# Moving the last Newton steps, a GpSimd subtraction, a queue of copies and the expert identity in a one-core language-model block

## The chip, the cores and the metric

The kernel runs on one core of a Trainium2 chip. The metric is the device time of one execution in microseconds (us), taken as the median of the runs shown. One further execution was recorded by the hardware profiler; all rows below come from it.

The engines are called PE (matrix multiply; its weight loads have a row of their own, PEld), DVE (VectorE), ACT (ScalarE), POOL (GpSimd) and SP (SyncE, which here only starts DMA transfers; SPq is its queue). Each engine works through its own list of instructions in order, and semaphores tie the lists together.

## The reference, cut to what matters

Eight sequences of 512 tokens go through an embedding, one causal attention block with 16 heads of 16, and a layer in which each token takes one of eight experts.

```
h = one_hot(x, 8000) @ tok_weight                     # [8, 512, 256], a row gather
q, k, v = split(layernorm(h) @ W_qkv.T)               # 16 heads of 16, rotary turn on q and k
h = h + (softmax(causal(q k^T / 4)) v) @ W_o.T
n = layernorm(h)
e = argmax(n @ gate_w.T)                              # one expert per token
h = h + n + n @ expert_w[e]
```

## The kernel before, in words

Everything stays in on-chip memory, and the eight sequences are taken one after the other as **bodies**: body s does the attention of sequence s, prepares the q and k of sequence f = s + 1, normalizes the embeddings of sequence n = s + 2 and finishes the residual, gate and routing of sequence b = s - 1. Flags `first` and `last` mark bodies 0 and 7. After body 7 an end part runs the experts over 39 tiles of 128 rows that were sorted by expert in device memory.

A body is 44 steps, t = 0 to 43, four groups of four heads (g = t // 11) with eleven units each. Every engine has a hand-written loop over t, and the number in an `if t == ...` decides where in that engine's list an instruction stands. Nothing reorders it. At each t the PE does one unit of pass 2 (scores transposed, read by the exponential), one unit of pass 1 (scores from which DVE takes the row maxima) that belongs 18 units ahead, and now and then something else: the PV products of a group (`pv`), a projection, a transposition.

Exactness comes from splitting. The turned q and k (`qk`, fp32) are cut into three bf16 parts: `high_part` on ACT (t = 7 for q, 14 for k) copies to bf16, `rest` on POOL subtracts it, `middle_part` on ACT (t = 11 and 18) copies the rest, `low_part` on POOL subtracts that. Here the index 0 stands for q and 1 for k. The parts are then copied by DMA into a stacked layout, `stack(engine, f, half, part, t)`, where `half` is the half of the heads: half 0 needs 24 copies and is read by the pass 1 unit at t = 26, half 1 needs 24 and is read four steps into the next body. The maxima of a group are split in the same way on DVE (`split_max`, four small instructions; at t = 3, 14, 25, 36), transposed on the PE (`turn_max`), copied by ACT into `mrow` (`max_row`) and written by SP into rows of the stacked q (`max_rows`); pass 2 of the group begins with a wait for that row.

The layer norm of sequence n (`front_norm`) is done on DVE in numbered pieces between the maxima: 0 to 3 statistics, 4 aggregation, 5 and 6 the start value of the inverse root, 7, 8 and 9 one Newton round each (three instructions on 128x4 numbers, L709, L711, L714), 10 the shift (L719).

At t = 14 POOL first waits for `m_rdy`, the end of `split_max` at t = 14, and only then runs its next large instruction. `divide` on DVE (t = 18) makes the attention output of group 0, and the PE's projection `tokens_by(bT, wo, 1, ...)` at t = 20 waits for it, since both use one bank.

```python
                        if t == 14:
                            pool.wait_ge(m_rdy.sem, m_rdy.at(s, 3))
                            low_part(f, 0)
                        if t == 16:
                            rest(f, 1)
```

`add_identity` on POOL adds 1 to the diagonal of the expert matrices in body 0; `mask_unit` (L448) zeroes the part above the diagonal of each exponential before `pv` may use it.

Of the kernel before, what the change touches and what calls it, by code (L numbers as in the profile page):

```python
# [34 lines left out]
P = 128  # L35
# [44 lines left out]
def tower(nc, x, weight, w_qk, w_v, w_o, w_gate, w_exp, rope, ident, identb, mask, tables, out):  # L80
# [31 lines left out]
    with ExitStack() as ctx:  # L112
# [200 lines left out]
        def _(sp):  # L313
# [34 lines left out]
            def body(s, first, last):  # L348
                f, b = s.plus(1), s.plus(-1)
                max_rows(s, 1)  # L350
                if last:
                    sp.wait_ge(pad_set.sem, 1)
                    pads(0, E // 2)
                if not last:
                    if s2_ps.due(s, 0):
                        sp.wait_ge(s2_ps.sem, s2_ps.at(s, 0))
                    stack(sp, f, 0, 0, 0)
                    stack(sp, f, 0, 1, 0)
                    stack(sp, f, 0, 0, 1)
                max_rows(s, 2)  # L360
                if last:
                    pads(E // 2, E + 1)
                if not last:
                    stack(sp, f, 0, 2, 0)
                    stack(sp, f, 0, 1, 1)
                    stack(sp, f, 0, 2, 1)
                    stack(sp, f, 1, 0, 0)
                max_rows(s, 3)
                if not last:
                    for part, t in ((1, 0), (2, 0), (0, 1), (1, 1), (2, 1)):  # L370
                        stack(sp, f, 1, part, t)
                    max_rows(f, 0)
                if not first:
                    sp.wait_ge(routed.sem, routed.at(b, 16 * T))
                    sp.sem_inc(xr_free.sem, 1)
# [26 lines left out]
        def _(pool):  # L402
# [46 lines left out]
                                        pattern=[[0, U2[k][2]], [1, P]],  # L449
                                        channel_multiplier=-1).then_inc(masked.sem, 1)  # L450

            def add_identity(c):

                pool.wait_ge(experts_in.sem, 16)
                diagonal = we[:, c, :, c * P:(c + 1) * P]
                nc.gpsimd.tensor_tensor(diagonal, diagonal, idf[:, :].unsqueeze(1).to_broadcast([P, E, P]),
                                        ALU.add).then_inc(we_rdy.sem, 1)

            def route(k, i):
# [17 lines left out]
            def body(s, first, last):  # L477
                f, b, n = s.plus(1), s.plus(-1), s.plus(2)
                for t in range(A2):
                    mask_unit(s, t // N2, t % N2)  # L480
                    if not last:
                        if t == 24 and n.c + 1 < B:
                            gather_start(n.plus(1))
                        if 25 <= t < 25 + T and n.c + 1 < B:
                            gather(n.plus(1), t - 25)
                        if t in (5, 6):
                            rope_sum(f, 0, t - 5)
                        if t == 8:
                            rest(f, 0)
                        if t in (10, 11):  # L490
                            rope_sum(f, 1, t - 10)
                        if t == 14:
                            pool.wait_ge(m_rdy.sem, m_rdy.at(s, 3))
                            low_part(f, 0)
                        if t == 16:
                            rest(f, 1)
                        if t == 19:
                            low_part(f, 1)
                    if first and t in (29, 31):
                        add_identity(t // 31)  # L500
                    if not first:
                        if t in ((31, 32, 34, 35) if last else (40, 41, 42, 43)):
                            route(b, (31, 32, 34, 35).index(t) if last else t - 40)
# [22 lines left out]
        def _(act):  # L526
# [95 lines left out]
            def body(s, first, last):  # L622
                f, n = s.plus(1), s.plus(2)
                for t in range(A2):
                    g, k = t // N2, t % N2
                    exp_unit(s, g, k)
                    if k == 3 and not (first and g == 0):
                        out_T(s if g else s.plus(-1), (g - 1) % G)
                    if t in (6, 17, 27 if last else 28):
                        max_row(s, g + 1, (M1, M0, M1 if last else M0)[g])  # L630
                    if not last:
                        if t == 7:
                            high_part(f, 0)
                        if t == 11:
                            middle_part(f, 0)
                        if t == 14:
                            high_part(f, 1)
                        if t == 18:
                            middle_part(f, 1)
                        if t in (26, 31):  # L640
                            v_half(s, t // 31)
                        if t == 38:
                            max_row(f, 0, M1)
                        if 20 <= t < 20 + T and n.c < B:
                            front_apply(n, t - 20)
                        if 32 <= t < 32 + T and not first:
                            apply_norm(1, s.plus(-1), h2, xn2, xn2_rdy, t - 32)
                        if t in (42, 43) and n.c < B:
                            xT(n, t - 42)
                    if t == 33 and last:  # L650
                        attn_T(s.plus(1), 0)
                    if not first:
                        if t in ((8, 9) if last else (13, 15)):
                            attn_T(s, t % 8 if last else t // 15)

            def tile_T(n):
                act.wait_ge(xi_ps.sem, n + 1)
# [16 lines left out]
        def _(dve):  # L674
# [238 lines left out]
            def body(s, first, last):  # L913
                f, b, n = s.plus(1), s.plus(-1), s.plus(2)
                for t in range(A1):
                    if not last or t + LEAD < A1:
                        maximum(*ahead(s, t))
                    if t % N1 == 3 and not (last and t // N1 == G - 1):
                        split_max(*ahead(s, t)[0:2])
                    if not last:  # L920
                        if t in (1, 4):
                            products(f, 0, t // 4, misc(t // 4))
                        if t in (6, 9):
                            products(f, 1, t // 9, misc((2, 4)[t // 9]))
                        for piece in {0: (0, 1), 2: (2,), 3: (3,), 5: (4,), 7: (5, 6, 7), 13: (8,),
                                      17: (9, 10)}.get(t, ()):
                            if n.c < B:
                                front_norm(n, piece)
                    if not first:
# [172 lines left out]
        def _(pe):  # L1102
# [188 lines left out]
            def body(s, first, last):  # L1291
                f, b, n = s.plus(1), s.plus(-1), s.plus(2)
                for t in range(A2):
# [89 lines left out]
                    if t in (25, 26) and not last:  # L1383
# [3 lines left out]
                        else:  # L1387
                            pe.wait_ge(h2_rdy.sem, h2_rdy.at(b, 2))
                        tokens_by(xnT, wv, t - 25, v_ps)
                    if t == 27 and last:  # L1390
                        pe.wait_ge(at_rdy.sem, at_rdy.at(s, 1))
                        turn_max(s, 3, M1)
                    if t == 28 and not last:
                        pe.wait_ge(v_rdy.sem, v_rdy.at(f, 1))
                        turn_max(s, 3, M0)
                    if t == 29:
                        if last:
                            pe.wait_ge(mt_rdy.sem, mt_rdy.at(s, 4))
                        else:
# [70 lines left out]
            def end(s):  # L1470
# [4 lines left out]
                pe.wait_ge(at_rdy.sem, at_rdy.at(s, 3))  # L1475
                turn_out(s, G - 1, misc(5))
                pe.wait_ge(ta_step.sem, N_TA)
                pe.wait_ge(we_rdy.sem, C)
                expert_tile(0)
                turn_tile(1)  # L1480
                pe.wait_ge(at_rdy.sem, at_rdy.at(s, G))
# [87 lines left out]
```

## Time and profile before

| | |
|---|---|
| median of 3 runs | 575.16 us (572.66 to 577.52) |
| the profiled execution's own time | 575.41 us |
| its span, first to last instruction | 573.6 us |
| PE, DVE, ACT, POOL busy | 511.0, 434.9, 303.4, 326.6 us |
| mean granted PE clock | 0.976 |

The span and the time of the same execution differ by 1.8 us. The PE is busy for 89% of the span, DVE for 76%. Rows of a timeline give start and length, then engine, line, operation and tiles; "x3" means that three equal instructions were merged, and a bracket says how long the engine had been idle and whose work ended that.

### The profile page before, as it was taken

To read this page: it belongs to the slowest core of one execution; us is meant where nothing else is said; L and a number is where in the kernel's file an instruction comes from. 1 tells how busy PE (TensorE), PEld (TensorE's weight loads), DVE (VectorE), ACT (ScalarE), POOL (GpSimd) and SP (SyncE) were. 2 spreads that over 40 slices of the span, in tenths; PEclk is the share of its full clock that TensorE was granted. 3 is DMA by queue.
4 is the path that set the end of the run, shared out by engine and by line. 5 is a ranking of instruction groups with operands and counts; after the bars stand their busy time and mean duration, and the time that the engine had idled before them with its cause. 6 is when DMAs were issued, how large, how long until landed. Compare 5 with 4: busy or idle time off the path is not lost.

```text
span 573.6 us, 11742 instructions
## 1 busy us (share of the span) xinstructions
PE 511.0 (89%) x3540; PEld 280.0 (49%) x3540; DVE 434.9 (76%) x1175; ACT 303.4 (53%) x584; POOL 326.6 (57%) x533
## 2 busy tenths in 40 slices
PE   7836979998999899989998999899999898899791
PEld 3413445445644455455545544555455453477461
DVE  2687996789888988898889878987778779467130
ACT  0030567547575766576657655766667556522120
POOL 3600388548655865586567656725672624447772
PEclk9987999999999999999999999999999999989897
DMA  5034423203231323132313231223132357485880
GB/s 143 14 100 128 164 77 89 71 13 81 72 121 44 80 73 120 45 80 74 126 35 80 77 125 31 77 67 128 31 89 71 113 76 113 150 271 211 263 267 9
DMA packets 47980, 57.33 MB, mean 100 GB/s; under 512 B 8738, under 2 KB 38849, under 8 KB 47785
## 3 DMA queue, kind: packets, MB, share of 16 engines
q1 hardware_dynamic: 40366, 41.09, 27.3%
q0 software_dynamic: 5968, 14.05, 6.8%
q10 hardware_dynamic: 1584, 1.44, 0.8%
q8 instruction: 29, 0.48, 0.3%
q14 instruction: 33, 0.26, 0.1%
HBM read 18.78 MB, written 15.94 MB: 61 GB/s over the span
## 4 chain that ended last, share of the span: by engine, by line
PE 57%; DVE 19%; issue 7%; SPq 6%; DMA 4%; POOL 3%; ACT 2%; POOLq 0%; ACTq 0%; DVEq 0%
PE ps L1124 10%; PE ps L1199 9%; PE ps L1132 9%; PE ps L1218 8%; DVE negm L754 8%; PE ps L1181 8%; SPq L302 5%; PE ps L1458 5%; PE ps L1184 2%; DVE qk L747 2%; DVE turn L747 2%; PE ps L1115 1%; DVE nv L709 1%; PE ps L1445 1%; PE ps L1161 1%
## 5 line engine op out<-in xcount | busy, mean ns | idle before, releaser
L754 DVE TENSOR_REDUCE negm<-ps 128x1 f32<-128x384 f32 (+3 forms) x352 | 215.2, 636 | 52.5 <-PE ps L1184 45.4
L574 ACT ACTIVATE probs<-ps 128x512 f32<-128x512 f32 (+1 forms) x352 | 189.2, 559 | 107.2 <-PE ps L1199 81.8
L448 POOL TENSOR_SCALAR_AFFINE_SELECT probs<-probs 128x128 f32<-128x128 f32 (+2 forms) x352 | 119.1, 347 | 175.7 <-ACT probs L574 167.4
L1199 PE MATMUL ps<-qs,ks 99*128 99x256 bf16 (+3 forms) x512 | 128.0, 302 | 10.2 <-ACT probs L574 8.0
L1181 PE MATMUL ps<-ks,qs 96*128 96x384 bf16 (+3 forms) x512 | 132.5, 303 | 1.0 <-DVE negm L754 0.9
L1218 PE MATMUL ps<-probs,vbuf 128*32 128x512 f32 (+3 forms) x1024 | 95.3, 445 | 2.0 <-POOL probs L448 2.0
L1199 PEld LDWEIGHTS ps<-qs,ks 99*128 99x128 bf16 x512 | 46.0, 98 | 77.8 <-ACT probs L574 37.5
L1184 PE MATMUL ps<-causal,idb 128*128 128x128 bf16 x384 | 82.0, 221 | 0.0
L1124 PE MATMUL ps<-xnT,wqk 128*128 128x512 f32 x128 | 68.6, 624 | 3.3 <-DVE qk L747 2.5
L528 ACT ACTIVATE xnT<-ps 128x256 f32<-128x256 f32 (+1 forms) x55 | 24.3, 446 | 73.0 <-PE ps L1445 45.0
L1181 PEld LDWEIGHTS ps<-ks,qs 96*128 96x128 bf16 x512 | 47.8, 98 | 26.1 <-DVE negm L754 11.5
L1458 PE MATMUL ps<-we,xnT 128*128 x156 | 45.4, 416 | 5.2 <-ACT xnT L528 2.5
L1184 PEld LDWEIGHTS ps<-causal,idb 128*128 128x128 bf16 x384 | 38.2, 99 | 21.2
L528 ACT ACTIVATE parts<-qk 128x1024 bf16<-128x1024 f32 x32 | 33.8, 1057 | 24.2 <-POOL qk L434 13.2
L421 POOL DMA_INDIRECT emb<-in_weight,ids x32 | 32.9, 1028 | 11.2 <-issue 8.8
L465 POOL DMA_INDIRECT routed_rows<-xr,pos x32 | 32.0, 1000 | 9.7 <-ACT probs L574 4.7
L1132 PE MATMUL ps<-wv,xnT 128*128 128x272 f32 x128 | 36.5, 408 | 0.5 <-DVE turn L747 0.5
L1132 PE MATMUL ps<-wo,bT 128*128 128x264 f32 x112 | 31.3, 402 | 6.1 <-DVE attn L783 6.0
L428 POOL TENSOR_TENSOR qk<-qk,turn 128x512 f32<-128x512 f32 x28 | 35.7, 1275 | 0.0
L1218 PEld LDWEIGHTS ps<-probs,vbuf 128*32 128x32 f32 x1024 | 20.2, 107 | 31.7 <-issue 21.0
L439 POOL TENSOR_TENSOR parts<-qk,parts 128x1024 bf16<-128x1024 f32 x14 | 29.9, 2134 | 8.2 <-DVE mparts L770 8.2
L1458 PEld LDWEIGHTS ps<-we,xnT 128*128 128x128 f32 x156 | 27.7, 198 | 13.8 <-issue 10.5
(130 smaller groups left out, 633.2 us busy)
## 6 DMA issues: line engine op xcount, KB each, us to landing
qs<-parts SPq DMA_DIRECT2D x186, 64.0 KB
ks<-parts SPq DMA_DIRECT2D x176, 64.0 KB
qs<-routed_rows SPq DMA_DIRECT2D x14, 258.0 KB, 3.6
ks<-routed_rows SPq DMA_DIRECT2D x14, 258.0 KB, 3.5
routed_rows<-pad SPq DMA_DIRECT2D x9, 258.0 KB, 7.2
we<-in_w_exp SPq DMA_DIRECT2D x1, 2048.0 KB, 7.9
vbuf<-routed_rows SPq DMA_DIRECT2D x6, 258.0 KB, 3.9
emb<-routed_rows SPq DMA_DIRECT2D x4, 258.0 KB, 3.9
```

The source lines that it names most:

```text
L428: nc.gpsimd.tensor_tensor(qk[:, t, eo, :], qk[:, t, eo, :], turn[:, t, eo, :], ALU.add if eo else ALU.subtract).then_inc(roped.sem, 1)
L448: nc.gpsimd.affine_select(out=v, in_=v, compare_op=ALU.is_ge, fill=zero, base=0, pattern=[[0, U2[k][2]], [1, P]], channel_multiplier=-1).t ...
L528: nc.scalar.activation(dst, src, ACT.Copy).then_inc(done.sem, 1)
L574: nc.scalar.activation(probs[:, n % RING, 0:w], ps[:, S2B + n % 2, 0:w], ACT.Exp, scale=HEAD_DIM ** -0.5).then_inc(exped.sem, 1)
L754: nc.vector.tensor_reduce(negm[:, g % 2, h0:h0 + n, i], ps[:, S1B + at % 3, 0:n * (i + 1) * P].rearrange("p (h w) -> p h w", h=n), AX.X, A ...
L1124: mm = pe.matmul(ps[:, bank, :], wqk[:, c, n, :], xnT[:, c, :], start=(c == 0), stop=(c == C - 1))
L1132: mm = pe.matmul(ps[:, bank + tile % 2, 0:w.shape[2]], src[:, c, tile * P:(tile + 1) * P], w[:, c, :], start=(c == 0), stop=(c == C - 1))
L1181: mm = pe.matmul(ps[:, bank, x_ * w:(x_ + 1) * w], q[0:TROWS, hd, i * P:(i + 1) * P], kk[0:TROWS, hd, 0:w], start=i > 0, stop=i == 0 and x ...
L1184: mm = pe.matmul(ps[:, bank, (x_ + 1) * w - P:(x_ + 1) * w], idb[:, :], causal[:, :], start=False, stop=True)
L1199: mm = pe.matmul(ps[:, S2B + at % 2, x_ * w:(x_ + 1) * w], ks[s.parity][:, hd, j * P:(j + 1) * P], qs[s.parity][:, hd, j * P:S], start=Tru ...
L1218: mm = pe.matmul(ps[32 * hh:32 * hh + 32, PVB, j * P:S], vaug[s.parity][:, j, g * GROUP + hh, :], pr[:, x_, :], start=(j == 0), stop=(j == ...
L1458: mm = pe.matmul(ps[:, YB[n % 3], 0:D], xinT[:, n % 2, c, :], we[:, c, bass.ds(e, 1), :].rearrange("p a d -> p (a d)"), start=(c == 0), st ...
```

## The change

Six edits of order. No arithmetic is added.

- DVE: of the front norm, piece 8 goes from t = 13 to t = 9, piece 9 from 17 to 13, and piece 10 from 17 to 14, ahead of `split_max`.
- POOL: behind the wait for `m_rdy` stands `rest(f, 1)` at t = 14, and `low_part(f, 0)` comes at t = 16. They change places.
- SP: the copies of q's middle and low parts of half 1 go ahead of `max_rows(s, 3)`, so that 12 copies stand before this row and 12 behind it, where it was 6 and 18.
- POOL, body 0: the identity is added in four pieces at t = 30, 32, 34, 39 and no longer in two at 29 and 31.
- ACT: in group 1 `out_T` goes from k = 3 to k = 4 (t = 15), and `attn_T(s, 1)` from t = 15 to 16.
- Body 7: the transposition of the last maxima goes from t = 27 to 28 on the PE, its copy on ACT likewise, and a `turn_out` from 29 to 30.

```diff
                     stack(sp, f, 1, 0, 0)
+                    stack(sp, f, 1, 1, 0)
+                    stack(sp, f, 1, 2, 0)
                 max_rows(s, 3)
                 if not last:
-                    for part, t in ((1, 0), (2, 0), (0, 1), (1, 1), (2, 1)):
-                        stack(sp, f, 1, part, t)
+                    for part in range(3):
+                        stack(sp, f, 1, part, 1)
                     max_rows(f, 0)
...
-            def add_identity(c):
+            def add_identity(c, half):
...
-                diagonal = we[:, c, :, c * P:(c + 1) * P]
-                nc.gpsimd.tensor_tensor(diagonal, diagonal, idf[:, :].unsqueeze(1).to_broadcast([P, E, P]),
+                diagonal = we[:, c, half * E // 2:(half + 1) * E // 2, c * P:(c + 1) * P]
+                nc.gpsimd.tensor_tensor(diagonal, diagonal, idf[:, :].unsqueeze(1).to_broadcast([P, E // 2, P]),
...
                             pool.wait_ge(m_rdy.sem, m_rdy.at(s, 3))
+                            rest(f, 1)
+                        if t == 16:
                             low_part(f, 0)
-                        if t == 16:
-                            rest(f, 1)
...
-                    if first and t in (29, 31):
-                        add_identity(t // 31)
+                    if first and t in (30, 32, 34, 39):
+                        add_identity(t // 34, t // 32 % 2 if t < 34 else t // 39)
...
-                    if k == 3 and not (first and g == 0):
+                    if k == (4 if g == 1 else 3) and not (first and g == 0):
                         out_T(s if g else s.plus(-1), (g - 1) % G)
-                    if t in (6, 17, 27 if last else 28):
+                    if t in (6, 17, 28):
...
-                        if t in ((8, 9) if last else (13, 15)):
-                            attn_T(s, t % 8 if last else t // 15)
+                        if t in ((8, 9) if last else (13, 16)):
+                            attn_T(s, t % 8 if last else t // 16)
...
                         maximum(*ahead(s, t))
+                    if t == 14 and n.c < B:
+                        front_norm(n, 10)
...
-                        for piece in {0: (0, 1), 2: (2,), 3: (3,), 5: (4,), 7: (5, 6, 7), 13: (8,),
-                                      17: (9, 10)}.get(t, ()):
+                        for piece in {0: (0, 1), 2: (2,), 3: (3,), 5: (4,), 7: (5, 6, 7), 9: (8,),
+                                      13: (9,)}.get(t, ()):
...
-                    if t == 27 and last:
+                    if t == 28 and last:
                         pe.wait_ge(at_rdy.sem, at_rdy.at(s, 1))
                         turn_max(s, 3, M1)
...
-                    if t == 29:
+                    if t == (30 if last else 29):
...
-                pe.wait_ge(we_rdy.sem, C)
+                pe.wait_ge(we_rdy.sem, 2 * C)
```

On DVE, body 1, from step 14 on, before: `negm<-ps` are the maxima, the four `mparts`/`mrest` rows `split_max`, the `nv`, `rs` and `shifts` rows the pieces 9 and 10.

```order
L754 TENSOR_REDUCE negm<-ps 128x1
L764 CAST mparts<-negm 128x16
L766 TENSOR_TENSOR mrest<-negm,mparts 128x16
L768 CAST mparts<-mrest 128x16
L770 TENSOR_TENSOR mparts<-mrest,mparts 128x16
L754 TENSOR_REDUCE negm<-ps 128x4
L754 TENSOR_REDUCE negm<-ps 128x2 x2
L709 TENSOR_TENSOR nv<-nv 128x4
L711 SCALAR_TENSOR_TENSOR nv<-nv 128x4
L714 SCALAR_TENSOR_TENSOR rs<-nv 128x4
L719 SCALAR_TENSOR_TENSOR shifts<-mv,rs 128x4
```

The same place now, from step 13 on (lines of the new file stand two further down).

```order
L711 TENSOR_TENSOR nv<-nv 128x4
L713 SCALAR_TENSOR_TENSOR nv<-nv 128x4
L716 SCALAR_TENSOR_TENSOR rs<-nv 128x4
L756 TENSOR_REDUCE negm<-ps 128x1
L721 SCALAR_TENSOR_TENSOR shifts<-mv,rs 128x4
L766 CAST mparts<-negm 128x16
L768 TENSOR_TENSOR mrest<-negm,mparts 128x16
L770 CAST mparts<-mrest 128x16
L772 TENSOR_TENSOR mparts<-mrest,mparts 128x16
L756 TENSOR_REDUCE negm<-ps 128x4
L756 TENSOR_REDUCE negm<-ps 128x2 x2
```

The last round and the shift stood behind `split_max` and three maxima; now they stand ahead of `split_max`.

On DVE, body 1, steps 9 to 13 before: `turn<-ps,trig` are the last rotary products of step 9, `rden` and `attn` the division at step 10, and the `nv` rows piece 8.

```order
L747 TENSOR_TENSOR turn<-ps,trig 128x512 x2
L754 TENSOR_REDUCE negm<-ps 128x1
L777 RECIPROCAL rden<-ps 128x16
L783 TENSOR_TENSOR attn<-ps,rden 128x4x64
L754 TENSOR_REDUCE negm<-ps 128x1 x3
L709 TENSOR_TENSOR nv<-nv 128x4
L711 SCALAR_TENSOR_TENSOR nv<-nv 128x4
L714 SCALAR_TENSOR_TENSOR nv<-nv 128x4
```

The same steps now.

```order
L749 TENSOR_TENSOR turn<-ps,trig 128x512 x2
L711 TENSOR_TENSOR nv<-nv 128x4
L713 SCALAR_TENSOR_TENSOR nv<-nv 128x4
L716 SCALAR_TENSOR_TENSOR nv<-nv 128x4
L756 TENSOR_REDUCE negm<-ps 128x1
L779 RECIPROCAL rden<-ps 128x16
L785 TENSOR_TENSOR attn<-ps,rden 128x4x64
```

Piece 8 went in front of the maximum and the division of step 10.

On POOL, body 1, steps 8 to 20 before: `AFFINE_SELECT` rows are the masks, `qk<-qk,turn` a rotary sum, `parts<-qk,parts` a low part, `qk<-qk,parts` a rest.

```order
L434 TENSOR_TENSOR qk<-qk,parts 128x1024
L448 AFFINE_SELECT probs<-probs 128x2x128
L448 AFFINE_SELECT probs<-probs 128x512
L428 TENSOR_TENSOR qk<-qk,turn 128x512
L448 AFFINE_SELECT probs<-probs 128x128
L428 TENSOR_TENSOR qk<-qk,turn 128x512
L448 AFFINE_SELECT probs<-probs 128x128 x3
L439 TENSOR_TENSOR parts<-qk,parts 128x1024
L448 AFFINE_SELECT probs<-probs 128x128 x2
L434 TENSOR_TENSOR qk<-qk,parts 128x1024
L448 AFFINE_SELECT probs<-probs 128x128 x2
```

The same steps now, from the second rotary sum on.

```order
L430 TENSOR_TENSOR qk<-qk,turn 128x512
L450 AFFINE_SELECT probs<-probs 128x128 x3
L436 TENSOR_TENSOR qk<-qk,parts 128x1024
L450 AFFINE_SELECT probs<-probs 128x128 x2
L441 TENSOR_TENSOR parts<-qk,parts 128x1024
L450 AFFINE_SELECT probs<-probs 128x128 x2
```

The rest of k and the low part of q changed places, with the two masks between them where they were.

## Rows read from the trace of the kernel before

**Rows 1.** Busy time by stretch: bodies 3 and 4 (stretch, length, busy, granted clock, DMA).

```profile
225.30:281.70 56.40, 54.40 (x407) 28.95 (x406) 49.63 (x134) 36.65 (x70) 37.01 (x63) 1.00 0.27 78
281.70:339.40 57.70, 54.64 (x409) 28.98 (x406) 49.71 (x134) 37.25 (x71) 38.27 (x65) 1.00 0.28 80
```

**Rows 2.** Waits of the whole run (us in total, times, longest).

```profile
PE ps L1132 <- DVE attn L783: 6.0, 5, 1.2
...
PE ps L1199 <- DMA qs<-mrow: 2.1, 3, 1.1
```

**Rows 3.** Waits of the PE in body 0.

```profile
PE ps L1199 <- ACT probs L574: 3.2, 2, 2.4
PE ps L1218 <- POOL probs L448: 1.4, 1, 1.4
```

**Rows 4.** Timeline of the PE in body 3: steps 13, 17, 20, 21, 26 and 33.

```profile
244.61 0.65 PE L1115 MATMUL ps<-idf,attn 128*128 128x128 f32 x4
...
248.26 0.34 PE L1199 MATMUL ps<-qs,ks 99*128 99x384 bf16 x1 [0.48 <-ACT probs L574]
...
254.05 1.16 PE L1132 MATMUL ps<-wo,bT 128*128 128x264 f32 x4 [1.19 <-DVE attn L783]
...
255.59 0.85 PE L1218 MATMUL ps<-probs,vbuf 128*32 128x384 f32 x8
...
262.56 0.38 PE L1179 MATMUL ps<-causal,idb 128*128 128x512 bf16 x1
...
271.24 0.39 PE L1199 MATMUL ps<-qs,ks 99*128 99x512 bf16 x1
```

**Rows 5.** Timeline of DVE in body 3.

```profile
241.23 1.28 DVE L747 TENSOR_TENSOR turn<-ps,trig 128x512 f32<-128x512 f32 x2
...
243.17 0.42 DVE L783 TENSOR_TENSOR attn<-ps,rden 128x256 f32<-128x256 f32 x1
...
245.31 0.85 DVE L709 TENSOR_TENSOR nv<-nv 128x4 f32<-128x4 f32 x1
...
246.43 0.21 DVE L714 SCALAR_TENSOR_TENSOR nv<-nv 128x4 f32<-128x4 f32 x1
...
250.84 2.07 DVE L719 SCALAR_TENSOR_TENSOR shifts<-mv,rs 128x4 f32<-128x4 f32 x1
...
253.57 0.42 DVE L783 TENSOR_TENSOR attn<-ps,rden 128x256 f32<-128x256 f32 x1
...
271.47 0.60 DVE L849 TENSOR_TENSOR gate<-gate,rank 128x32 f32<-128x32 f32 x1
```

**Rows 6.** Timeline of POOL in body 3.

```profile
242.40 0.99 POOL L448 TENSOR_SCALAR_AFFINE_SELECT probs<-probs 128x256 f32<-128x256 f32 x2
...
244.85 1.28 POOL L428 TENSOR_TENSOR qk<-qk,turn 128x512 f32<-128x512 f32 x1
...
248.16 2.13 POOL L439 TENSOR_TENSOR parts<-qk,parts 128x1024 bf16<-128x1024 f32 x1 [1.28 <-DVE mparts L770]
...
250.76 2.12 POOL L434 TENSOR_TENSOR qk<-qk,parts 128x1024 f32<-128x1024 f32 x1
...
271.40 0.63 POOL L448 TENSOR_SCALAR_AFFINE_SELECT probs<-probs 128x512 f32<-128x512 f32 x1 [1.32 <-ACT probs L574]
```

**Rows 7.** Timeline of ACT in body 3, `middle_part` of step 18.

```profile
252.92 1.06 ACT L528 ACTIVATE parts<-qk 128x1024 bf16<-128x1024 f32 x1 [2.03 <-POOL qk L434]
```

**Rows 8.** Timeline of SP's queue in body 3, and one row of the chain at its next end.

```profile
254.00 4.43 SPq L302 DMA_DIRECT2D ks<-parts  x6
258.47 3.89 SPq L302 DMA_DIRECT2D qs<-parts  x6
266.64 0.76 SPq L325 DMA_DIRECT2D qs<-mrow  x1
...
336.44 2.98 DMA qs<-mrow
```

**Rows 9.** Timeline of POOL in body 0, the second identity.

```profile
102.09 2.34 POOL L456 TENSOR_TENSOR we<-we,idf 128x1024 f32<-128x1024 f32 x1
```

## The prediction

> **What bounds the kernel now.** I read the table of stretches first, cut at the bodies. In body 3 the PE is busy for 54.40 of 56.40 us at full granted clock, while DVE has 49.63 us of work and POOL and ACT about 37 [rows 1]. So the PE sets the length of a body, and all that an edit of order can win there is the 2.0 us in which the PE stands still. Next I read who made it wait. In bodies 1 to 5 it waits 1.2 us each, 6.0 in all, for DVE's `attn` [rows 2]; in the timeline this is the projection of step 20, which starts at 254.05 after 1.19 us of idleness, and at step 17 there is a wait of 0.48 for ACT [rows 4]. At three places of the run it waits for a maxima row, 2.1 us in all [rows 2]; body 4 is 1.3 us longer than body 3 for that [rows 1].
>
> Then I followed the 1.19 us back. DVE's `attn` begins at 253.57. Three instructions before it on DVE stands L719, four numbers per partition, which took 2.07 us from 250.84 [rows 5]. An equally small L714 took 0.21 [rows 5]. POOL ran `rest(f, 1)` from 250.76 to 252.88 [rows 6], and L719 ended at 252.91: it stood still until POOL had finished. ACT's `middle_part` waited 2.03 us for the same POOL instruction and began at 252.92 [rows 7], with two exponentials queued behind it that the PE needs at steps 20 and 21. So one late POOL instruction holds up DVE by locking it out, and ACT by its result.
>
> **The change part by part, in body 3.**
>
> *DVE and the lock.* Pieces 9 and 10, L719 among them, now lie ahead of `split_max`, and POOL begins its next large instruction only behind that. So L719 can't meet `rest` any more: 2.07 falls to 0.2, and the last four instructions cost 0.8 in place of some 3. What it costs is that `m_rdy` comes later by these 0.8, corrected by what piece 8 does. Piece 8 took from 245.31 to 246.64, its first instruction 0.85 of it beside a rotary sum that ended at 246.13 [rows 5, 6]. Now it follows the products that end at 242.51 [rows 5], where POOL runs two masks from 242.40 to 243.39 [rows 6]. From below it costs three times 0.21, about 0.65. From above it costs all the time until the masks are done, 243.39 plus 0.21, which is 1.1. I take 1.1, because of one row: L849, which is as small, took 0.60 from 271.47 beside a 512-wide mask of POOL that ran from 271.40 to 272.03 [rows 5, 6]. Masks of that width lock DVE out too. So piece 8 costs 1.1 where it took 1.3; piece 9 comes at about 246.5, after the rotary sum. `m_rdy` moves by 0.8 less 0.2, from just before 248.16 [rows 6] to about 248.8.
>
> The Trainium skill has this as a rule ("SBUF — State Buffer", section "Who interferes with whom"): a DVE instruction with two SBUF inputs and a GpSimd instruction that reads SBUF exclude each other for a whole instruction. L719 and L849 agree with it. It speaks against the move of piece 8, since it counts every mask: by it piece 8 costs 1.1 here, and where one goes by the 0.21 of L714, which ran while POOL had 128-wide masks, it costs 0.65 and the time is that of the second rival.
>
> *POOL.* `rest(f, 1)` runs from 248.8 to 250.95 (2.12), two masks take about 0.5 (the gap from 250.29 to 250.76 before `rest` [rows 6]), the low part 2.13 to 253.6, and the masks of steps 17 and 18 another 0.5, to 254.1. Before, they were done at about 253.4. The PV product of step 21 needs them; it stood at 255.59 [rows 4]. If the PE comes 1.2 us earlier it stands at 254.4 and is just free; if it comes 1.65 earlier it waits 0.2. Cover for the swap is therefore thin, 0.3 us.
>
> *ACT.* `middle_part` begins at 251.0 and no longer at 252.92, and the exponentials behind it come 1.9 earlier, which leaves nothing of that wait for the PE at step 21. In steps 14 to 16 two copies go behind an exponential each, which takes away the wait of 0.48 at step 17.
>
> *DVE's division.* From 248.8 on: three maxima (1.8), one more (0.5), reciprocal and `attn` (0.7) end at 251.8. The PE would be ready at 254.05 less 1.19, that is 252.86. The wait at step 20 is gone, with 1 us to spare.
>
> *The PE at step 13.* Piece 8 now stands ahead of the maximum and the division of step 10. That `attn` ended at 243.59 [rows 5]; 1.1 later it ends at 244.7, and the PE's transposition of it stood at 244.61 [rows 4]. With the maximum that frees the bank of step 13 I put the new wait at 0.45, bounds 0 and 0.6. It uses up the 0.48 won at step 17. So a body gains 1.2 us, between 0.7 and 1.67 (1.19 + 0.48). Bodies 1 to 5: 6.0.
>
> *SP's queue.* Copies cost 0.65 each (six in 3.89 [rows 8]). The low part of q now ends at 253.6, and eight copies of half 0 stand from there on; the last is issued at 253.6 + 7 x 0.65 = 258.15, where it was 257.8 (254.00 + 4.43 - 0.61 [rows 8]). Pass 1 of step 26 stood at 262.56 [rows 4], now at 261.4, so 3.2 us are left for landing. The trace has no landing time of these copies; the one row of a transfer into the same tile shows 2.98 [rows 8], and I take that no wait arises. If the cover were gone, each tenth would be the PE's. Behind them twelve copies of half 1 run to 266.6, and only then goes the row for group 3, issued at 266.64 before [rows 8]. Its pass 2 stood at 271.24 [rows 4], now 270.05; with 2.98 it lands at 269.6. No cost, again by a thin margin of 0.45. Behind it there are now 12 copies and not 18, so the row for the next body goes out at 266.6 + 0.8 + 7.8 = 275.2; before, it was the queue that set that row, as in the chain before body 5, where it left at 336.44 [rows 8]. Two of the three waits for rows lie at such a place. The third, 0.3, lies inside body 7. Gain 1.8.
>
> *Body 0.* Its waits for ACT are 3.2 us and its wait for POOL 1.4 [rows 3]. The first have the same cause as above, but without projections of b the PE reaches step 26 sooner and then needs the copies of half 0, whose issue the swap doesn't bring forward. I take 0.4, bounds 0 and 3.2. The wait for POOL came from an identity of 2.34 us [rows 9] ahead of masks; halves of about 1.2 with masks between them fit. I take 1.4, bounds 0 and 1.4.
>
> *Bodies 6 and 7.* Body 6 has no front norm; it wins the 0.48 of step 17: 0.4. In body 7 the PE no longer waits at step 27 for the split, and gets its row later; the routing behind it hangs on DVE. 0, bounds 0.5 either way.
>
> Sum: 6.0 + 1.8 + 0.4 + 1.4 + 0.4 = 10.0 us. From the profiled execution's 575.41 that gives 565.4; its median of three runs lies 0.25 lower, so 565.2.
>
> **The rivals.**
>
> *The lock only moves.* Piece 9 meets the rotary sum (1.28 [rows 6]) or further masks, and `m_rdy` comes 1.2 us later still. Then the masks of step 18 are ready at 255.3, and the PV of step 21 starts there and not at 254.4: a body gains 0.3. 1.5 + 1.8 + 0.2 + 1.4 + 0.4 leaves 570.1. For it speaks that DVE is busy without a gap there; against it, that piece 9 comes after 246.13.
>
> *The lock hardly bites.* Masks cost piece 8 nothing, step 13 doesn't wait, and a body gains 1.65: 2.2 more, and with a little more in body 0, 562.7. For it speaks the 0.21 beside small masks; against it L849.
>
> *The copies of half 0 come too late.* Landing takes over 3.2 us, so that the PE gives back at step 26 what it won at step 20: 0.2 a body, 571 in all. Against it stands 2.98.
>
> *Slower: the maxima row behind twelve copies.* The row of group 3 leaves at 266.6 at the earliest and must land by 270.05. With a landing of L the PE waits L - 3.45 in each of the seven bodies 0 to 6. At 4.9 this eats the whole gain of 10; at 6 it costs 18 and gives 583. No wait of the trace points to so long a landing, but this row shares its queue with copies.
>
> **How the numbers follow.** The forecast has 0.55, the lock that hardly bites 0.22, the lock that moves 0.12, late copies 0.08, the late row 0.03. One per cent, about what a measurement of this kernel can tell from no change, is 5.75 us, a bound of 569.4. Forecast and second rival lie below it: with a little of the others, 0.80 faster; 0.16 within; 0.04 slower. The range reaches from 561.5, a little under the second rival for the spread of the runs, to 570.5, which takes in the first.
>
> **What would show it.** Right: L719 at 0.2 in all bodies; `rest(f, 1)` starting within 0.1 of `split_max`; the wait of the PE for `attn` at step 20 gone, the period of bodies 1 to 5 near 55.2, no PE wait for `qs<-mrow` at a body's start, no wait for POOL in body 0. Wrong: new PE waits for POOL's masks at step 21, for a DMA at steps 26 or 33, or a wait at step 13 of more than 0.6.

## The result, and the profile after

The changed kernel took 568.46 us in the median of 6 runs (567.38 to 569.76), the kernel before 576.84 on the same chip (6 runs, 572.66 to 583.55). The longest of those six, 583.55, is a slow run that the ratio leaves out, and the median of the other five is 576.15. The ratio is 0.987, interval 0.9832 to 0.9909, so it is faster by 1.3%. The forecast of 565.2 was 3.3 us too low; 568.46 lies in its range, nearer to the time of the rival in which the lock only moves (570.1), and that, at another place than the rival's, is what happened. The 576.15 is 1.0 above the median that the forecast started from, so the gain is the fairer comparison: 7.7, midway between the 10.0 of the forecast and the 5.3 of that rival. The profiled execution took 567.7 with a span of 566.0, which is 7.6 less than before.

The table of stretches of the kernel after, cut at the same landmarks as [rows 1], has body 3 and body 4 (stretch, length, busy time of PE, PEld, DVE, ACT and POOL, granted clock, DMA share, GB/s):

```profile
222.45:278.47 56.02, 54.36 (x409) 29.02 (x407) 48.19 (x134) 36.63 (x70) 37.18 (x63) 1.00 0.27 80
278.47:334.49 56.02, 54.36 (x409) 29.02 (x407) 48.20 (x134) 36.63 (x70) 37.12 (x63) 1.00 0.28 80
```

Body 4 is now as long as body 3: the wait for the row of the next body is gone. But body 3 went only from 56.40 to 56.02, where the forecast had 55.2. The PE still stands still for 1.66 us in each. The waits of the PE over the whole run (us in total, times, longest) say for whom. Two rows of the kernel before, beyond those of [rows 2]:

```profile
PE ps L1199 <- ACT probs L574: 8.0, 12, 2.4
...
PE ps L1181 <- DVE negm L754: 0.9, 4, 0.3
```

The changed kernel:

```profile
PE ps L1185 <- DVE negm L756: 7.6, 9, 1.3
...
PE ps L1203 <- ACT probs L576: 2.8, 6, 0.7
...
PE ps L1203 <- DMA qs<-mrow: 0.7, 2, 0.4
```

The 6.0 us at the projection and two thirds of the 2.1 for rows [rows 2] are gone, and what the PE waited for ACT fell from 8.0 to 2.8. In their place stands a wait that was 0.9 in all before and is 7.6 now, 1.3 in each of bodies 1 to 5: the PE at step 13, for a maximum of DVE. The timeline of the PE in body 3 shows it (the first two rows), and that steps 17, 20, 21, 26 and 33 (the last five) don't wait any more, or still don't, against [rows 4]:

```profile
240.59 0.39 PE L1203 MATMUL ps<-qs,ks 99*128 99x512 bf16 x1
242.33 0.39 PE L1185 MATMUL ps<-ks,qs 96*128 96x512 bf16 x1 [1.34 <-DVE negm L756]
...
246.43 0.34 PE L1203 MATMUL ps<-qs,ks 99*128 99x384 bf16 x1
...
250.87 1.11 PE L1136 MATMUL ps<-wo,bT 128*128 128x264 f32 x4
...
252.36 0.85 PE L1222 MATMUL ps<-probs,vbuf 128*32 128x384 f32 x8
...
259.33 0.38 PE L1183 MATMUL ps<-causal,idb 128*128 128x512 bf16 x1
...
268.01 0.39 PE L1203 MATMUL ps<-qs,ks 99*128 99x512 bf16 x1
```

What DVE did at that time, and POOL beside it (two timelines of the same stretch):

```profile
239.58 0.40 DVE L711 TENSOR_TENSOR nv<-nv 128x4 f32<-128x4 f32 x1
240.01 0.55 DVE L713 SCALAR_TENSOR_TENSOR nv<-nv 128x4 f32<-128x4 f32 x1
240.60 1.20 DVE L716 SCALAR_TENSOR_TENSOR nv<-nv 128x4 f32<-128x4 f32 x1
241.72 0.55 DVE L756 TENSOR_REDUCE negm<-ps 128x1 f32<-128x384 f32 x1
...
245.66 0.15 DVE L721 SCALAR_TENSOR_TENSOR shifts<-mv,rs 128x4 f32<-128x4 f32 x1
```

```profile
239.56 0.99 POOL L450 TENSOR_SCALAR_AFFINE_SELECT probs<-probs 128x256 f32<-128x256 f32 x2
240.52 1.26 POOL L430 TENSOR_TENSOR qk<-qk,turn 128x512 f32<-128x512 f32 x1
...
246.66 2.14 POOL L436 TENSOR_TENSOR qk<-qk,parts 128x1024 f32<-128x1024 f32 x1 [1.16 <-DVE mparts L772]
```

Read the ends. The two masks take half of 0.99 each and end at about 240.05 and 240.55, the rotary sum of k ends at 241.78. L711 ends at 239.98, L713 at 240.56, L716 at 241.80. Each of the three tiny instructions of piece 8 ended with another instruction of POOL, and the whole piece took 2.2 us. The maximum that the PE waits for comes only behind it. L721, 2.07 before [rows 5], is 0.15: that lock is gone, as meant.

The PE's wait is then 0.9 longer than the forecast had it, and what follows comes later than forecast by nearly as much. `rest(f, 1)` starts at 246.66, and ACT's `middle_part` at 248.96 without a wait (2.03 of one before, [rows 7]). On SP's queue twelve copies stand ahead of the row of group 3 at 264.56, and the row of the next body goes out at 273.36:

```profile
256.70 7.82 SPq L302 DMA_DIRECT2D qs<-parts  x12
264.56 0.76 SPq L325 DMA_DIRECT2D qs<-mrow  x1
265.37 7.85 SPq L302 DMA_DIRECT2D ks<-parts  x12
273.36 0.76 SPq L325 DMA_DIRECT2D qs<-mrow  x1
```

Body 0 lost its one wait for POOL of 1.4 and most of that for ACT [rows 3], but four others came up: for masks, for copies, for a row and for the split. The waits of the PE there:

```profile
PE ps L1222 <- POOL probs L450: 0.8, 2, 0.5
PE ps L1183 <- DMA ks<-parts: 0.8, 1, 0.8
PE ps L1203 <- ACT probs L576: 0.6, 2, 0.5
...
PE ps L1203 <- DMA qs<-mrow: 0.3, 1, 0.3
PE ps L1158 <- DVE mparts L772: 0.2, 1, 0.2
```

By landmarks (the first product of q of each body in DVE's timeline, and at the end the first load of routed rows on SP's queue) the 7.6 us of the two profiles split thus: until the start of body 0, 0.7; body 0, 1.25; bodies 1 to 5, 3.40, of which 1.45 are the two waits for a row that are gone (0.15 at the start of body 3, 1.3 at that of body 5) and 5 x 0.39 the rest; bodies 6 and 7 until the routing, 1.3; the tail behind them 1.0, in which the granted clock was 0.91 before and 0.96 after.

### The profile page after: what moved, and what is told of

Same layout as the page of the kernel before. It is cut to its first block, busy times and chain, and to the rows that moved or that the text cites. A ratio compares the mean times of both kernels' runs of the same rounds, so it can differ in the third digit from the quotient of the medians.

```text
span 566.0 us, 11744 instructions
## 1 busy us (share of the span) xinstructions
PE 508.6 (90%) x3540; PEld 278.6 (49%) x3540; DVE 423.6 (75%) x1175; ACT 302.7 (53%) x584; POOL 326.8 (58%) x535
## 4 chain that ended last, share of the span: by engine, by line
PE 67%; DVE 13%; DMA 6%; issue 5%; SPq 4%; POOL 2%; ACT 1%; POOLq 0%; ACTq 0%; DVEq 0%
PE ps L1203 11%; PE ps L1222 11%; PE ps L1128 10%; PE ps L1185 10%; PE ps L1136 9%; PE ps L1462 4%; DVE negm L756 4%; SPq L302 3%; PE ps L1188 3%; PE ps L1119 3%; DVE qk L749 2%; PE ps L1165 2%; DVE turn L749 2%; DVE nv L716 1%; PE ps L1183 1%
## 5 line engine op out<-in xcount | busy, mean ns | idle before, releaser
L1462 PE MATMUL ps<-we,xnT 128*128 x156 | 43.4, 401 | 5.1 <-ACT xnT L530 3.5
L436 POOL TENSOR_TENSOR qk<-qk,parts 128x1024 f32<-128x1024 f32 x14 | 29.9, 2136 | 7.3 <-DVE mparts L772 6.7
```

Of the source, the lines that this page charges most:

```text
L1462: mm = pe.matmul(ps[:, YB[n % 3], 0:D], xinT[:, n % 2, c, :], we[:, c, bass.ds(e, 1), :].rearrange("p a d -> p (a d)"), start=(c == 0), st ...
```

## The experiments

The theory from here on is A: piece 8 at step 9 meets three instructions of POOL, and is locked out by each in turn. The rival O: it is only the place ahead of the maximum that costs, POOL beside it or not. Lines are those of each kernel. A time is a median, and "a body" is the period from body to body in bodies 1 to 5. The ratio to the kernel before, with its interval, is worked out from the single runs and differs by up to 0.3% from the quotient of the two medians. The first four kernels ran on one chip (before 577.73, 13 runs), the next four on another (577.04, 22 runs), the last four on a third (577.95, 7 runs).

**Piece 8 two steps earlier**, behind the products of step 6, where POOL has nothing to do.

```diff
...
-  7: (5, 6, 7), 9: (8,), 13: (9,)
+  7: (5, 6, 7, 8), 13: (9,)
...
```

> The changed kernel with piece 8 of the front norm at step 7, right behind piece 7, and no longer at step 9. Theory L (the lock): piece 8 cost 2.2 us at step 9 since its three instructions met two masks and then the rotary sum of GpSimd, and this made the new 1.3 us wait of the PE at step 13. At step 7 GpSimd stands idle: the three instructions take 0.16 each, the wait at step 13 is gone, the period of bodies 1 to 5 falls from 56.0 to about 54.7, the whole to about 562. Theory O (order alone: any work of VectorE ahead of the maximum of step 10 costs that): the wait goes too, the same 562. If neither is the cause, 568 stays.

563.67 us, ratio 0.9728 (0.9672 to 0.9784); a body takes 54.5. The run was repeated on the third chip as the base of the last three below, and these are that run's rows, DVE and then POOL in body 2:

```profile
178.96 0.16 DVE L711 TENSOR_TENSOR nv<-nv 128x4 f32<-128x4 f32 x1
179.16 0.16 DVE L713 SCALAR_TENSOR_TENSOR nv<-nv 128x4 f32<-128x4 f32 x1
179.36 0.16 DVE L716 SCALAR_TENSOR_TENSOR nv<-nv 128x4 f32<-128x4 f32 x1
...
185.16 0.85 DVE L711 TENSOR_TENSOR nv<-nv 128x4 f32<-128x4 f32 x1
```

```profile
179.80 0.41 POOL L450 TENSOR_SCALAR_AFFINE_SELECT probs<-probs 128x256 f32<-128x256 f32 x1 [1.70 <-ACT probs L576]
...
184.72 1.27 POOL L430 TENSOR_TENSOR qk<-qk,turn 128x512 f32<-128x512 f32 x1
```

In the gap of POOL before 179.80 the same three instructions take 0.16 each. Piece 9 still meets a rotary sum (0.85 at 185.16), and the PE has no wait behind it. In each body the 1.34 is gone, and only 0.3 of waiting is left. The order on DVE has changed here too, so O isn't yet excluded.

**The order on DVE as in the changed kernel, the rotary sum of k a step later on POOL.**

```diff
-  if t in (10, 11):
-      rope_sum(f, 1, t - 10)
+  if t in (11, 12):
+      rope_sum(f, 1, t - 11)
```

> The changed kernel with GpSimd's two rotary sums of k at steps 11 and 12, not 10 and 11; VectorE's order as in the changed kernel. Theory L: the last instruction of piece 8 no longer stands behind the rotary sum, 1.20 us falls to 0.3 or less, piece 8 costs about 1.1, the wait at step 13 falls from 1.3 to 0.4 or less and a body wins 0.9: about 564. Theory O: nothing changes, 568.5.

566.69 us, 0.9776 (0.972 to 0.9833). Piece 8 in body 2, DVE, then POOL:

```profile
183.88 0.40 DVE L711 TENSOR_TENSOR nv<-nv 128x4 f32<-128x4 f32 x1
184.31 0.55 DVE L713 SCALAR_TENSOR_TENSOR nv<-nv 128x4 f32<-128x4 f32 x1
184.90 0.16 DVE L716 SCALAR_TENSOR_TENSOR nv<-nv 128x4 f32<-128x4 f32 x1
```

```profile
183.86 0.99 POOL L450 TENSOR_SCALAR_AFFINE_SELECT probs<-probs 128x256 f32<-128x256 f32 x2
185.00 0.29 POOL L450 TENSOR_SCALAR_AFFINE_SELECT probs<-probs 128x128 f32<-128x128 f32 x1 [0.15 <-ACT probs L576]
185.27 1.28 POOL L430 TENSOR_TENSOR qk<-qk,turn 128x512 f32<-128x512 f32 x1
```

L716 fell from 1.20 to 0.16 with the sum out of its way; the two that stand beside masks kept their 0.40 and 0.55. The wait of step 13 is 0.3, a body 55.0:

```profile
185.58 0.39 PE L1185 MATMUL ps<-ks,qs 96*128 96x512 bf16 x1 [0.30 <-DVE negm L756]
```

DVE's order is that of the changed kernel, so as the whole cause O has fallen: it can hold for no more than these 0.30, and the other 1.04 came from the sum. Piece 8 now took 1.2, near the 1.1 that the forecast had put it at. The time is 2.7 above the 564 that was expected, though a body won the whole 1.0: in the profiled execution the tail behind the routing took 81.1 at a granted clock of 0.88, where the changed kernel's took 78.1 at 0.96.

**Piece 8 at step 8**, a place where the large `rest` of q runs on POOL.

```diff
...
-  7: (5, 6, 7), 9: (8,), 13: (9,)
+  7: (5, 6, 7), 8: (8,), 13: (9,)
...
```

> The changed kernel with piece 8 at step 8, where VectorE stands idle for 0.8 us but GpSimd begins the rest of q (2.1 us) a moment later. Theory L: one or two of the three instructions lie beside that rest and one of them takes up to 2 us; the maximum of step 9 and the products behind it come later, and the body is as long as in the changed kernel or longer: 568 to 576. Theory O: 0.6 us of work in a gap of 0.8, as good as at step 7: 562.

567.86 us, 0.9805 (0.9745 to 0.9865), a body 55.5. DVE, POOL and then PE in body 2:

```profile
183.49 2.07 DVE L716 SCALAR_TENSOR_TENSOR nv<-nv 128x4 f32<-128x4 f32 x1
```

```profile
183.41 2.13 POOL L436 TENSOR_TENSOR qk<-qk,parts 128x1024 f32<-128x1024 f32 x1
```

```profile
187.75 0.39 PE L1185 MATMUL ps<-ks,qs 96*128 96x512 bf16 x1 [0.81 <-DVE negm L756]
```

The last instruction of the piece took 1.20 beside a rotary sum and 0.16 beside nothing, and takes 2.07 beside a `rest`. The piece takes 2.6 us here, more than in the changed kernel, and yet, against what was expected, a body is shorter by 0.5: the PE waits at the same step 13 for the same maximum, but 0.81 and not 1.34. The piece is 0.4 longer, but it begins where DVE has nothing to do. In the changed kernel DVE stands idle at that place for 0.80:

```profile
237.91 0.56 DVE L756 TENSOR_REDUCE negm<-ps 128x1 f32<-128x384 f32 x1 [0.80 <-PE ps L1188]
```

So the length of the piece alone isn't the price; the idle time of DVE that it fills goes off it.

**POOL's two parts in the order of before**, the rest as changed.

```diff
   if t == 14:
...
-      rest(f, 1)
+      low_part(f, 0)
   if t == 16:
-      low_part(f, 0)
+      rest(f, 1)
```

> The changed kernel with GpSimd's order of before: behind the wait for the split the low part of q at step 14, the rest of k at step 16. Theory A (the swap pays through ScalarE): the middle part of k begins about 2.5 us later, the exponential behind it is late for the PE at step 21, which waits 0.8 or so in bodies 0 to 6: about 573. Theory B (only the lock on the shift counted, and the earlier Newton rounds cured that alone): no change, 568.5.

578.16 us, 0.9991 (0.9963 to 1.0019): nothing is left of the gain, and a body takes 57.25, 0.85 more than before. Waits of the PE in bodies 1 to 5, and ACT's `middle_part` in one of them:

```profile
PE ps L1185 <- DVE negm L756: 6.7, 5, 1.3
PE ps L1203 <- ACT probs L576: 5.3, 5, 1.1
```

```profile
258.32 1.06 ACT L530 ACTIVATE parts<-qk 128x1024 bf16<-128x1024 f32 x1 [2.38 <-POOL qk L436]
```

With the new places of the pieces `split_max` comes later, and so does `rest`; in its old place it holds ACT for 2.38. That gives 1.1 of waiting for exponentials in each body on top of the 1.34, and 10.7 for ACT in the whole run where the changed kernel has 2.8. The direction was expected, not the size. L721 takes 0.15 here too, and no wait for `attn` is left in these bodies: the move of the pieces by itself ends the lock on the shift, and what the swap adds goes to ACT.

**The pieces at their old steps**, the rest as changed.

```diff
-                    if t == 14 and n.c < B:
-                        front_norm(n, 10)
...
-                        for piece in {0: (0, 1), 2: (2,), 3: (3,), 5: (4,), 7: (5, 6, 7), 9: (8,),
-                                      13: (9,)}.get(t, ()):
+                        for piece in {0: (0, 1), 2: (2,), 3: (3,), 5: (4,), 7: (5, 6, 7), 13: (8,),
+                                      17: (9, 10)}.get(t, ()):
```

> The changed kernel with the pieces 8, 9 and 10 of the front norm where they stood before (13, 17, 17), the swap on GpSimd kept. Theory L: the shift now lies beside the low part of q and takes 2 us as before, the attention output of step 18 comes as late as before, the PE waits 1.2 for it, bodies 1 to 5 last 56.4 again; with what the other edits bring about 572. Rival (the swap alone, through ScalarE, did the work): 568 as the changed kernel or less, since the wait at step 13 is gone.

572.09 us, 0.9917 (0.988 to 0.9954), a body 56.40. DVE, POOL, and the waits of the whole run:

```profile
248.97 2.07 DVE L721 SCALAR_TENSOR_TENSOR shifts<-mv,rs 128x4 f32<-128x4 f32 x1
```

```profile
248.88 2.13 POOL L441 TENSOR_TENSOR parts<-qk,parts 128x1024 bf16<-128x1024 f32 x1
```

```profile
PE ps L1134 <- DVE attn L785: 8.4, 5, 1.7
```

The swap alone doesn't free L721: now it is the low part that locks it out for 2.07. The PE waits 1.7 for `attn` in place of 1.2; the 0.48 for ACT ahead of it is gone, and a body is as long as before. With the other edits in place, the move of the pieces without the swap gives a body of 57.25 and the swap without the move one of 56.40, neither shorter than before; together they take 0.4 off, and with piece 8 in a gap of POOL 1.9.

**SP's order alone**, on the kernel before (the diff is the change's own first part).

> The kernel before with the copies of q's middle and low parts put ahead of the maxima row of group 3, nothing else changed. Theory Q (the queue set the row of the next body): the PE's waits for a row at the start of bodies 5 and 7 go, 1.8 us less than before, ratio 0.997. Rival: the row of group 3 now leaves later and the PE waits for it at step 33 in every body, some tenths each: 1 to 4 us more than before.

574.25 us, 0.9948 (0.9919 to 0.9977). No wait for a row is left at the starts of bodies. For the row of group 3 behind twelve copies the PE waits 0.2 in body 0 and not at all in bodies 1 to 6. A body takes 56.40 as before. The forecast's 1.8 lies in the interval, which goes from 1.3 to 4.7 us.

**The identity in four alone**, on the kernel before.

> The kernel before with the identity in four pieces, nothing else changed. Theory: the PE's wait of 1.4 us for GpSimd's masks in body 0 goes, ratio 0.9975, which is less than the runs spread. Rival: one of the four pieces of 1.25 us stands ahead of another mask and the wait comes back there: ratio 1.000.

574.82 us, 0.997 (0.9927 to 1.0014), which by itself can't be told from no change. In its trace the wait of body 0 for POOL is gone, and the waits for ACT [rows 3] are as they were.

**The changed kernel again.**

> The changed kernel itself, beside the three others on the same chip: ratio 0.987 as measured (0.983 to 0.991), some 5 us more than with piece 8 at step 7 (0.973).

569.32 us, 0.9841 (0.9793 to 0.9888), a body 56.02.

**The base of the last three**: piece 8 at step 7, again.

> The kernel with piece 8 behind products(f, 1) of step 6, run again as the base for three kernels that each undo one more edit: 563.7 +- 1.5, period of bodies 1 to 5 54.5, only a PE wait of 0.3 for DVE in each.

560.41 us, 0.9697 (0.9653 to 0.974), a body 54.51. The time is 3.3 below what was expected on another chip; the ratios of this kernel there and here agree within their intervals. In both it is faster than the changed kernel beside the same kernel before.

**SP's order of before** in it.

```diff
   stack(sp, f, 1, 0, 0)
-  stack(sp, f, 1, 1, 0)
-  stack(sp, f, 1, 2, 0)
   max_rows(s, 3)
...
-      for part in range(3):
-          stack(sp, f, 1, part, 1)
+      for part, t in ((1, 0), (2, 0), (0, 1), (1, 1), (2, 1)):
+          stack(sp, f, 1, part, t)
```

> Piece 8 behind step 6, with SP's order of before (the row of group 3 ahead of eleven copies, six copies more ahead of the next body's row). Theory: SP's queue sets the next body's row, and sets it harder the shorter a body is; a body is now 1.9 shorter than in the kernel before, so PE waits for the row (qs from mrow) come back at the starts of several bodies: 1 to 7 us more than the base, 565 to 571. Rival: the order of SP's issues made no difference but for two places of the kernel before; all of SP's work moves forward with the bodies, and the time stays within 1 of the base.

563.14 us, 0.9744 (0.9694 to 0.9793), 2.7 more than the base. Body 2 takes 54.85 and body 4 55.81, the others 54.51. Waits for rows are 1.9 in all, where the base has 0.5; the longest stands at the start of body 5, and another of 0.5 at that of body 7:

```profile
PE ps L1201 <- DMA qs<-mrow: 1.1, 1, 1.1
```

The order of SP pays, but of the bodies 1 to 5 only two became longer.

**ACT's order of before** in it.

```diff
-  if k == (4 if g == 1 else 3) and not (first and g == 0):
+  if k == 3 and not (first and g == 0):
...
-  if t in ((8, 9) if last else (13, 16)):
-      attn_T(s, t % 8 if last else t // 16)
+  if t in ((8, 9) if last else (13, 15)):
+      attn_T(s, t % 8 if last else t // 15)
```

> Piece 8 behind step 6, with ACT's two copies of steps 14 to 16 ahead of an exponential each, as before. Theory: the copies behind one exponential each are what took away the PE's wait for ACT of 0.48 at step 17; undone, it comes back in five or six bodies, 2.4 to 3 more than the base, about 566.5. Rival: the swap of POOL's two parts alone took it away, since the exponentials of the step come no later than their place in ACT's row; then no wait for ACT and the time of the base within 0.7.

563.67 us, 0.9744 (0.9701 to 0.9788), 3.3 more than the base. A body takes 55.00. The wait of the whole run for ACT is 6.4 where the base has 2.8:

```profile
PE ps L1203 <- ACT probs L576: 6.4, 12, 0.8
```

The 0.48 of step 17 is back in bodies 1 to 6, as expected: ACT's two copies, not POOL's swap, took it away.

**The last body as before** in it (the maximum's transposition and its row at step 27, the out turn at 29).

> Piece 8 behind step 6, with the three edits of the last body undone (the maximum's transposition and its row at step 27, the out turn at 29). Theory: the routing behind body 7 hangs on DVE, so a PE wait for attn of 0.5 to 1 at step 27 comes back in body 7 but the end moves by no more than 0.5. Rival: the PE sets the end of body 7, and the wait is paid in full, 0.9 more than the base; which three rounds can hardly tell, but the landmark of the routing DMA in the trace can.

560.81 us, 0.9694 (0.9649 to 0.9738), 0.4 more than the base and well within its interval. One wait is back, in body 7:

```profile
PE ps L1158 <- DVE mparts L772: 1.6, 3, 0.9
```

From the first product of q in body 6 to the first load of routed rows it takes 94.5 us, the base 94.3. The PE's later waits in body 7 for ACT, POOL and the row are smaller by nearly as much (2.4 here, 3.1 in the base): who comes 0.9 later waits 0.7 less for the next.

## Why the prediction was right, and which term was off

*What bounds the kernel.* Right. The PE sets a body's length, and each kernel's body follows the sum of the PE's waits: 1.66 and 56.02 in the changed one, 0.33 and 54.51 with piece 8 at step 7, 2.72 and 57.25 without the swap. Without its waits a body is 54.2 to 54.5 in every kernel here.

*DVE and the lock.* L719 is freed, 2.07 to 0.15, and the wait for `attn` in bodies 1 to 5 is gone. The move of the pieces did this: without the swap L721 is at 0.15 too, and with the swap but without the move at 2.07. The swap is worth what it takes off ACT, 1.05 of the PE's waiting in a body.

*The term that failed: piece 8, and with it the wait of step 13.* The forecast put piece 8 at 1.1, "all the time until the masks are done", and the wait at 0.45 with an upper bound of 0.6. They were 2.2 and 1.34. The mechanism was the right one, lockout by POOL, but it was applied to the masks alone. POOL starts a rotary sum as the second mask ends, and takes the place before the third instruction of piece 8 does. The trace before had this. POOL has two rotary sums there; [rows 6] shows the later one, at 244.85, and the forecast reckons as if that were the next thing that POOL does. The timeline of POOL in body 3 of the kernel before, read without a gap, has the earlier one too:

```profile
243.36 1.29 POOL L428 TENSOR_TENSOR qk<-qk,turn 128x512 f32<-128x512 f32 x1
244.59 0.30 POOL L448 TENSOR_SCALAR_AFFINE_SELECT probs<-probs 128x128 f32<-128x128 f32 x1
```

From 243.36, where the masks end and the forecast let DVE go on, it runs to 244.65: with that row the upper bound of piece 8 is 2.1 or so and not 1.1, and the wait of step 13 some 1.5. A row left out of a timeline was taken for a gap. The run with the sums a step later gives back 1.04 of the 1.34, with piece 8 at 1.2 and a wait of 0.3 at step 13. The rival in which the lock only moves had put this sum beside piece 9; that piece took 0.16 or less for each instruction.

The Trainium skill's rule ("SBUF — State Buffer", section "Who interferes with whom"), by which a DVE instruction with two SBUF inputs and a GpSimd instruction that reads SBUF exclude each other for a whole instruction, agrees with the ends of all these rows: the third instruction of piece 8 ended at 241.80, and the sum beside it at 241.78. The measured part that matters here is that the lock is taken anew at each instruction.

*The sum.* In place of 1.2 a body gained 0.39 (1.19 + 0.48 - 1.34 is 0.33). Over five bodies that is 4.0 less than forecast. The other terms: SP's rows 1.45 in bodies 1 to 5 and 0.6 in body 7 (waits for rows there went from 1.0 to 0.4), in place of 1.8; body 0 1.25 in place of 1.8; ACT's wait in body 6 0.5 in place of 0.4. The start and the tail, 0.7 and 1.0, weren't in the sum. In the start DVE waited 8.85 us for the first gathered rows before and 8.48 after, and the PE 13.0 and 12.7 for the first copies, code that the change doesn't touch. The tail of the other runs took from 77.0 to 81.1 us, at a granted clock of 0.94 and 0.88, so I don't count it as gain. The profile's 7.6 thus holds about 5.9 that the change explains (1.25 + 3.40 + 1.3), of 10.0 forecast; that the total came nearer than this is luck.

*POOL and ACT.* Right in bodies 1 to 5: no wait at step 21, no wait of `middle_part`. ACT's wait at step 17 was rightly given to the two copies; undoing them brought back 0.49 in each body.

*SP's queue.* Right in both rivals that it denied: no PE wait for copies of half 0 and none for the row of group 3 behind twelve copies in bodies 1 to 6. The row left 3.45 us ahead of its use (264.56 against 268.01), as worked out, and that sufficed. Only in body 0 the row cost 0.29.

*Body 0.* The identity's 1.4 was won. The waits for ACT fell from 3.2 to 0.6, but 2.1 came back: 0.8 for masks, 0.8 for the copies of half 0 that the forecast named, 0.3 for a row and 0.2 for the split. By the waits 0.5 of the ACT part remained, about the 0.4 of the forecast; by the landmarks nothing did, for the body won 1.25 in all, less than the identity's 1.4.

*Body 7.* Forecast at nothing; measured alone it is 0.4 with intervals that overlap, and the landmarks of the two traces agree within 0.2.

*The forecast's own signs.* The L721 of the front norm is at 0.16 or less in every body, `rest(f, 1)` starts 0.1 behind `split_max`, and the waits for `attn` at step 20 and for a row at a body's start are gone. Two signs of being right failed: a body takes 56.0 and not 55.2, and in body 0 the PE still waits for POOL. Of the signs of being wrong, the wait of more than 0.6 at step 13 stands in bodies 1 to 5, and new waits at steps 21, 26 and 33 in body 0 alone.

What stays open is the price of the identity's part by itself: its run alone holds anything from no gain to 4 us, and only the wait that it removes, 1.4, says more.

## What to carry to other kernels

A DVE instruction of four numbers costs what POOL happens to run beside it, so before one is moved, follow POOL's queue from its new start until POOL has a gap, not until the instruction that runs just then is over. What it costs the kernel is set by the idle time of DVE that it fills and by who waits for the next DVE instruction: the same piece took 2.6 us at step 8, beginning in 0.8 of such idle time, and cost less than with 2.2 at step 9. And of two edits that each free another engine either may be worth nothing alone, as the move (DVE) and the swap (ACT) were here to a body, so price a pair as a pair.

## What was not expected of the hardware

Three consecutive DVE instructions of 128 x 4 numbers ended each with another POOL instruction: 0.40 and 0.55 beside 256-wide masks of half of 0.99 each, 1.20 beside a 1.26 rotary sum, where each takes 0.16 beside nothing. In that stretch DVE got in exactly one instruction between two of POOL's, and POOL's durations grew by nothing that shows (1.26 to 1.28 for that sum with or without it).
